# The turn order of a Taylor attention stage, the layout of its stack, and the engine of the keys' products

**Trace summary.** How to read it: one execution, slowest core, us unless ns; L and a number is a source line. 1 busy time by engine, 2 the same in 40 slices (tenths; PEclk the granted TensorE clock), 3 DMA queues, 4 the chain that set the end, 5 groups by cost and what they waited for, 6 DMA issues and landing times. The chain is left out here.

```text
span 2048.1 us, 55032 instructions; the slowest of 8 cores (2028.4 to 2048.1 us)
## 1 busy us (share of the span) xinstructions
PE 1712.4 (84%) x23836; PEld 1277.6 (62%) x23836; DVE 1440.2 (70%) x2397; ACT 843.8 (41%) x1306; POOL 521.5 (25%) x384
## 2 busy tenths in 40 slices
PE   5788888888888888768878779999585899999976
PEld 4667777777777777657778777877473233333333
DVE  5656666656666565469999975777767569999927
ACT  4333333333333333232222226455172357777761
POOL 3112222222221111037787753343300000000000
PEclk8999999999999999988999999999786569999988
DMA  7323423333333333120000000000025412322100
GB/s 181 58 53 56 66 58 59 64 53 64 64 63 57 54 54 54 29 88 1 1 1 1 1 19 1 1 1 1 1 109 151 85 20 46 54 40 41 20 1 11
DMA packets 121152, 91.22 MB, mean 45 GB/s; under 512 B 12856, under 2 KB 112832, under 8 KB 119360
## 3 DMA queue, kind: packets, MB, share of 16 engines
q1 hardware_dynamic: 120624, 86.81, 21.9%
q10 hardware_dynamic: 288, 0.89, 0.2%
HBM read 58.29 MB, written 29.10 MB: 43 GB/s over the span
## 5 line engine op out<-in xcount | busy, mean ns | idle before, releaser
L2049 DVE TENSOR_REDUCE soft_pm<-soft_ring 128x1 f32<-128x1024 f32 x256 | 310.5, 1223 | 64.6 <-PE soft_ring L2103 62.4
L2038 ACT ACTIVATE soft_pk<-soft_ring 128x1024 f32<-128x1024 f32 x256 | 260.2, 1025 | 144.7 <-PE soft_ring L2113 144.5
L581 ACT ACTIVATE tay_pk<-tay_sc 128x1024 f32<-128x1024 f32 x64 | 65.6, 1025 | 408.7 <-PE tay_ob L110 401.9
L377 POOL TENSOR_TENSOR tay_ka<-tay_lin 128x2048 f32<-128x2048 f32 x32 | 125.8, 3931 | 367.8 <-PE tay_jn L722 349.4
L2139 PE MATMUL soft_acc<-soft_pk,x_V 128*32 128x256 f32 x2048 | 175.6, 423 | 2.1 <-ACT soft_pk L2038 0.9
L402 DVE TENSOR_TENSOR tay_xnT_rest<-tay_ring,tay_xnT_high 128x256 fp32r<-128x256 f32 x32 | 13.6, 424 | 172.8 <-ACT tay_xnT_high L527 172.7
L110 PE MATMUL tay_jn<-tay_vt,tay_ka 128*32 128x65 f32 x3968 | 82.9, 221 | 39.6 <-DVE tay_S L476 22.9
L110 PE MATMUL tay_ob<-tay_vt,tay_pk 128*32 128x65 f32 x4096 | 84.3, 241 | 33.8 <-issue 33.7
L110 PEld LDWEIGHTS tay_jn<-tay_vt,tay_ka 128*32 128x32 f32 x3968 | 73.6, 110 | 57.2 <-issue 49.4
L2282 POOL MEMSET moe_before<- 128x64 f32 x1 | 0.2, 151 | 424.5 <-POOLq L2169 424.5
L101 PE MATMUL ffn_y<-f_wdT_high,ffn_hqT_high 128*128 128x256 f32 x192 | 67.6, 352 | 47.4 <-DVE ffn_hqT_rest L1093 46.8
(11 more groups left out here) (457 smaller groups left out, 4893.5 us busy)
## 6 DMA issues: line engine op xcount, KB each, us to landing
tay_stack<-pieces_of_qk SPq DMA_DIRECT2D x128, 128.0 KB, 4.4
soft_k<-k SPq DMA_DIRECT2D x72, 128.0 KB, 4.0
pieces_of_qk<-tay_compact_high SPq DMA_DIRECT2D x64, 128.0 KB, 2.1
pieces_of_qk<-tay_compact_rest SPq DMA_DIRECT2D x64, 128.0 KB, 2.0
tay_stack<-pieces_of_qk SPq DMA_DIRECT2D x128, 64.0 KB, 3.5
k<-pj_parts SPq DMA_DIRECT2D x16, 512.0 KB, 3.3
x_X<-in_x SPq DMA_DIRECT2D x3, 1024.0 KB, 15.2
soft_q<-q SPq DMA_DIRECT2D x93, 32.0 KB, 3.7
```

Source lines behind the costliest of these rows:

```text
L377: pool.tensor_tensor(ka[n % 2][:, :, :].rearrange("p h (d i) -> p h d i", i=F), lin[n % 3][:, 1, :, 0:F].unsqueeze(2).to_broadcast([P, H, ...
L581: act.activation(pk[:, half, :, :], sc[:, :, :], ACT.Square, bias=1.0).then_inc(squared, 1)
L2038: act.activation(pk[:, t % 2, 2 * half:2 * half + 2, :], ring[:, SLOT["sc", t, half], :, :], ACT.Exp).then_inc(exp_done, 1)
L2049: dve.tensor_reduce(pm[h % 2][:, qt, kb:kb + 1], ring[:, SLOT["max", h, qt, kb], :, :], axis=AX.XY, op=ALU.max).then_inc(max_done, 1)
```

**Old kernel.**

| | before |
|---|---|
| time, median of 3 runs | 2077.65 us (2045.78 to 2115.94) |
| time of the profiled execution | 2049.76 us |
| span of its slowest core | 2048.1 us (2028.4 to 2048.1 over the cores) |
| TensorE (PE) busy | 1712.4 us, 84% |
| VectorE (DVE) busy | 1440.2 us, 70% |
| ScalarE (ACT) busy | 843.8 us, 41% |
| GpSimd (POOL) busy | 521.5 us, 25% |

**Task.**

```python
q, k = (hidden @ W.T).reshape(b, l, 16, 16)       # 16 features a head
v    = (hidden @ Wv.T).reshape(b, l, 16, 64)
qf, kf = taylor_exp(q), taylor_exp(k)             # 1, x, and all products x_i * x_j
for each chunk:
    attn = (qf @ kf.T) * causal_mask
    num  = attn @ v + qf @ S
    den  = attn.sum(-1) + qf @ z
    y    = num / den
    S, z = S + kf.T @ v, z + kf.sum()
x = x + y @ Wo.T
```

**Patch.**

`TURN` begins with the turned x, the compact parts and the projection; the scores of the next tile (`sc`) come behind the outputs and the join of the same half. `STEPS` follows: in each half the state's addition comes ahead of the masking, and the queries' products come third. The keys' products go from GpSimd to VectorE, two tiles ahead, behind the last addition to the state. The copy of queries and keys in memory is laid out by the stack's rows, with 8 stores of a tile (4 before) and 8 loads with long contiguous rows.

```diff
--- before.py
+++ after.py
@@ -208,8 +208,7 @@
     UNITS = H + NG
     KC = H * F // P
     ROW_TILES, HALF_ROWS = 2, 64
-    Q_HIGH, K_REST, Q_REST, K_HIGH = range(4)
-    STORES, LOADS = 4, 4 * ROW_TILES
+    STORES, LOADS = 4 * KC, 4 * ROW_TILES
     JOINS = [(0, 7), (7, 14), (14, UNITS)]
     NJ = len(JOINS)
 
@@ -265,9 +264,9 @@
 
         READ = {"xT": (x_rest, 1), "qk": (qk_moved, 1), "v": (v_moved, NV), "bq": (q_moved, 1), "c": (c_rest, 1),
                 "a": (a_moved, NG), "yT": (y_rest, NY), "p": (x_done, 1)}
-        TURN = [("sc", 1, 0), ("xT", 3, 0), ("p", -1, 0), ("c", 2, 0), ("out", 0, 0), ("jn", 0, 0), ("a", 1, 0),
-                ("sc", 1, 1), ("a", 1, 1), ("out", 0, 1), ("jn", 0, 1), ("a", 1, 2), ("a", 1, 3), ("bq", 2, 0),
-                ("jn", 0, 2), ("qk", 3, 0), ("v", 3, 0), ("yT", 0, 0), ("v", 3, 1), ("yT", 0, 1)]
+        TURN = [("xT", 3, 0), ("c", 2, 0), ("p", -1, 0), ("out", 0, 0), ("jn", 0, 0), ("sc", 1, 0), ("a", 1, 0),
+                ("a", 1, 1), ("out", 0, 1), ("jn", 0, 1), ("sc", 1, 1), ("a", 1, 2), ("a", 1, 3), ("jn", 0, 2),
+                ("bq", 2, 0), ("qk", 3, 0), ("v", 3, 0), ("yT", 0, 0), ("v", 3, 1), ("yT", 0, 1)]
         ORDER = [(kind, i + lag, part) for i in range(-3, NT + 1) for kind, lag, part in TURN
                  if 0 <= i + lag < NT and not (kind == "jn" and i + lag == NT - 1)]
         RING = [item for item in ORDER if item[0] in READ]
@@ -332,31 +331,31 @@
                 def stack_up(n):
                     b = pieces_of_qk[n % 2]
 
-                    def store(which, half, t):
-                        rows = b[which * H * F:(which + 1) * H * F].rearrange("(c p) t -> p c t", p=P)
-                        sp.dma_start(rows, t[:, half, :, :].bitcast(F32)).then_inc(compact_out, 16)
-
-                    def fetch(r, s, first, count, to):
+                    def store(pair, w, t):
+                        for c in range(KC):
+                            some = slice(c * (P // (2 * F)), (c + 1) * (P // (2 * F)))
+                            sp.dma_start(b[pair, :, w, some, :].rearrange("q h t -> h q t"),
+                                         t[:, w, c, :].bitcast(F32)).then_inc(compact_out, 16)
+
+                    def fetch(r, s, to, rows):
                         row = r * HALF_ROWS + s * F
-                        rows = b[first * H * F:(first + count) * H * F].rearrange("(q r f) t -> r f q t", r=2, f=F)
-                        sp.dma_start(to[row:row + F].bitcast(F32), rows[r]).then_inc(stack_in, 16)
+                        sp.dma_start(to[row:row + F].bitcast(F32), rows).then_inc(stack_in, 16)
                     sp.wait_ge(c_moved, n + 1)
                     if n >= 2:
                         sp.wait_ge(stack_in, 16 * LOADS * (n - 1))
-                    store(Q_HIGH, 0, compact.high)
-                    store(K_HIGH, 1, compact.high)
+                    store(0, 0, compact.high)
+                    store(1, 1, compact.high)
                     sp.wait_ge(c_rest, n + 1)
-                    store(Q_REST, 0, compact.rest)
-                    store(K_REST, 1, compact.rest)
+                    store(0, 1, compact.rest)
+                    store(1, 0, compact.rest)
                     sp.wait_ge(compact_out, 16 * STORES * (n + 1))
                     if n >= 1:
                         sp.wait_ge(sc_ready, 2 * n)
-                    both = stack[:, :, :, :].rearrange("p w h t -> p (w h) t")
                     for r in range(ROW_TILES):
-                        fetch(r, 0, Q_HIGH, 1, stack[:, 0, :, :])
-                        fetch(r, 0, K_HIGH, 1, stack[:, 1, :, :])
-                        fetch(r, 1, Q_HIGH, 2, both)
-                        fetch(r, 2, Q_REST, 2, both)
+                        of = slice(r * F, r * F + F)
+                        for s in range(2):
+                            fetch(r, 0, stack[:, s, :, :], b[s, of, s, :, :])
+                            fetch(r, 1 + s, stack[:, :, :, :], b[s, of, :, :, :])
 
                 for i in range(-3, NT + 1):
                     if 0 <= i + 2 < NT:
@@ -367,20 +366,7 @@
             @block.gpsimd
             def _(pool):
                 make_constants(pool)
-
-                def key_products(n):
-                    pool.wait_ge(qk_moved, n + 1)
-                    if n == 0:
-                        pool.wait_ge(w_rest, 2)
-                    if n >= 2:
-                        pool.wait_ge(jn_ready, NJ * (n - 1))
-                    pool.tensor_tensor(ka[n % 2][:, :, :].rearrange("p h (d i) -> p h d i", i=F),
-                                       lin[n % 3][:, 1, :, 0:F].unsqueeze(2).to_broadcast([P, H, F // 2, F]),
-                                       windows(lin[n % 3], 1), ALU.mult).then_inc(ka_done, 1)
-
                 for i in range(-3, NT + 1):
-                    if 0 <= i + 1 < NT:
-                        key_products(i + 1)
                     normalize_piece(pool, i - TURNS - 1)
                     finish_piece(pool, i - TURNS - 1)
 
@@ -430,12 +416,15 @@
                     dve.tensor_tensor(t[:, :, :, D8:W], t[:, :, :, 0:F // 2], t[:, :, :, F // 2:F], ALU.mult
                                       ).then_inc(lin_done, 1)
 
-                def products(n):
-                    if n >= 1:
+                def products(n, part):
+                    t, out, done = lin[n % 3], (qa, ka[n % 2])[part], (qa_done, ka_done)[part]
+                    if n >= 1 and part == 0:
                         dve.wait_ge(a_ready, NG * n)
-                    dve.tensor_tensor(qa[:, :, :].rearrange("p h (d i) -> p h d i", i=F),
-                                      lin[n % 3][:, 0, :, 0:F].unsqueeze(2).to_broadcast([P, H, F // 2, F]),
-                                      windows(lin[n % 3], 0), ALU.mult).then_inc(qa_done, 1)
+                    if n >= 2 and part == 1:
+                        dve.wait_ge(jn_ready, NJ * (n - 1))
+                    dve.tensor_tensor(out[:, :, :].rearrange("p h (d i) -> p h d i", i=F),
+                                      t[:, part, :, 0:F].unsqueeze(2).to_broadcast([P, H, F // 2, F]),
+                                      windows(t, part), ALU.mult).then_inc(done, 1)
 
                 def keep_causal(n, half):
                     dve.wait_ge(squared, 2 * n + half + 1)
@@ -484,9 +473,10 @@
                     dve.wait_ge(x_done, n + 1)
                     dve.bn_stats(g.six[:, n, :], x)
 
-                STEPS = [(products, 1, ()), (rest_of_x, 3, ()), (add, -1, ()), (rest_of_compact, 2, ()),
-                         (scale, 0, (0,)), (keep_causal, 1, (0,)), (add_state, 0, (0,)), (norm, 4, ()),
-                         (scale, 0, (1,)), (keep_causal, 1, (1,)), (add_state, 0, (1,)), (add_state, 0, (2,)),
+                STEPS = [(rest_of_x, 3, ()), (rest_of_compact, 2, ()), (products, 1, (0,)), (add, -1, ()),
+                         (scale, 0, (0,)), (add_state, 0, (0,)), (keep_causal, 1, (0,)), (norm, 4, ()),
+                         (scale, 0, (1,)), (add_state, 0, (1,)), (keep_causal, 1, (1,)), (add_state, 0, (2,)),
+                         (products, 2, (1,)),
                          (last_products, 3, ()), (rest_of_y, 0, (0,)), (rest_of_y, 0, (1,))]
 
                 norm(0)
@@ -2499,7 +2489,7 @@
     g = Globals()
     k1 = nc.dram_tensor("k1", (D, NP, T), F32, kind="Internal").ap()
     q1 = nc.dram_tensor("q1", (D, NP, BLK), F32, kind="Internal").ap()
-    pieces_of_qk = nc.dram_tensor("pieces_of_qk", (2, 4 * H * F, P), F32, kind="Internal").ap()
+    pieces_of_qk = nc.dram_tensor("pieces_of_qk", (2, 2, 2 * F, 2, H // 2, P), F32, kind="Internal").ap()
     quantized = nc.dram_tensor("quantized", (len(weight_pieces()), P, D), F32, kind="Internal").ap()
     with Scope(nc, "all") as st:
         g.ident = st.sb("ident", [P, P])
```

**Forecast.** TensorE was taken to set the first stage's pace. Per tile, 3.2 us less holes, 0.3 more at the turn's end and 0.4 from the clock gave 95 us at most; 85 taken from 2050 gave 1965 us, range 1920 to 2010.

**Effect.** The kernel now needs 4.5% less time.

The kernel after takes 1991.88 us (median of 4 runs, 1945.84 to 2025.84) against 2064.52 us before (median of 4, 2045.78 to 2115.94): faster, with a ratio of 0.9554 and a 95% interval of 0.9464 to 0.9644. It stands beside 2049.76 us before.

A forecast was written before the change was run, and what follows sets the result against it.

The forecast's parts named there:

- the holes: TensorE's idle time in the first stage: 3.8 us a tile, of which 3.2 us were expected nearly gone.
- the clock: TensorE's granted clock in the first stage, 0.95, lowered after holes: its recovery should give back 0.4 us a tile.
- The holes have one main source: First stage: ScalarE's square waits 348.5 us in 53 waits for the outputs, holding up the turned x, VectorE and TensorE.
- The saving of a tile: First stage: 3.2 us less, 0.3 more at the turn's end, 0.4 back from the clock: 3.3 us in some 29 tiles.
- the first three holes: TensorE's waits ahead of joins, second outputs and turned products: 82.3 us, 3.2 us a tile, expected nearly gone.
- the turn's end: TensorE's hole ahead of the projection, waiting for the last y halves: stays or grows to 0.8 to 1 us.
- The keys' products on VectorE: The products moved from GpSimd add 2.28 us a tile to VectorE, behind the last addition, ahead of the last y halves.
- VectorE's load: VectorE's work a tile in the first stage: from about 16.3 to 18.6 us, under TensorE's 23.
- The strongest way to the slower side: A fuller VectorE delays the y halves over 4 us a tile, TensorE's holes reach 5 us: 2095 us; slower 0.05.
- The layout: Stores and loads of the stack have more than 10 us of slack in the new order; no gain counted.

**Why the prediction held, and which of its steps did not.**

The prediction was 1965 us (1920 to 2010) with a gain of 85 us, from TensorE's holes in the first stage; the kernel took 1991.88 us in the median and 1945.84 us in the profiled execution, 0.9554 of the time before (0.9464 to 0.9644), some 91 us less than 2050. The place, the sign and the sum were right. Of the terms, the holes were put too high and the clock too low; that they nearly cancel is luck.

**The main cause.** TensorE sets the pace of the first stage, and the two orders together, TensorE's and ScalarE's turn and VectorE's steps, take away the waits that made it stand still. With both orders alone the kernel ran at 0.9535 of the time before (0.9463 to 0.9608), the same as with the whole change. Between 100 and 700 us a tile of 128 tokens went from 26.6 to 23.4 us: 1.9 us fewer holes (3.88 to 1.95) and 1.2 us less busy time (22.70 to 21.50) for the same 540 products, at a granted clock of 1.00 instead of 0.95. Over all 31 steps between additions to x the profiled cores save 74 us, and the pipeline fills 10 us sooner (first addition to x at 76.0 us instead of 85.6), so the stage ends 84 us earlier there; in the median of the cores it is 90 us, 797.1 for 887.0. The spans of the profiled cores differ by 104 us. Some 20 us of that lie behind the stage, where nothing was changed: from the last addition to the end the core of before took 1166.0 us and that of after 1145.6, with a clock of 0.60 against 0.83 in one stretch of 100 us, and another core of before took 1140.8 us there. They are not counted as a gain of the change.

**"The holes have one main source": too strong.** The prediction blamed ScalarE's square, which stood ahead of the turned (transposed) x and waited for the outputs, 6.6 us each time in the mean. With the square's half of the scores moved alone, VectorE's wait for the turned x (5.8 us a tile) vanished, but the kernel ran at 0.984 (0.975 to 0.993): about a third of the gain. The holes came back ahead of the projection (28.8 us in 600 us of the trace, 13.7 before) and as waits of the second scores, 3.6 us a tile in all for 3.9 before. With TensorE's and ScalarE's new turn alone there was no gain, 0.999 (0.994 to 1.004): VectorE's old order masked first, so the addition that the third join (the last of the three state updates of a tile) waits for stood behind a mask that waited for a square, and TensorE lost 2.1 us a tile there. With VectorE's new steps alone the kernel was slower, 1.052 (1.036 to 1.067): VectorE then waited 8.0 us a tile for the turned x with the queries' products still behind it. Each order takes away one blockage and sets up another that the other order takes away. The prediction had named both moves, but not that either is worth little or less than nothing without the other.

**The saving of a tile: right as a sum, mis-sized in its terms.** The prediction had a tile of 26.9 us with 3.8 us of holes, and in the same stretch it is 26.6 with 3.9. It put the saving at 3.3 us: 3.2 us less of the first three holes, 0.3 more at the turn's end, 0.4 back from the clock. Measured were 3.1 us: 1.9 from all the holes and 1.2 from the clock. Of the 95 us that 29 such tiles would give, the prediction took 85. The 31 steps gave 74, since the last five steps of the stage, 21.7 us each before, did not get shorter (22.3 us); the sooner filling, which was not in the sum, gave 10.

**The first three holes "nearly gone": by three quarters.** Ahead of the joins (state updates), the second outputs (those of the second half of the heads) and the turned products TensorE stood 73.1 us in 600 us before (26.2, 28.3, 18.6), 3.2 us a tile, and 20.4 after (19.7, 0.5, 0.2), 0.8 us a tile: a fall of 2.4 us where 3.2 was expected. That VectorE's lateness made them holds for the second outputs too, where the profile names no releaser: each of the 23 waits of before ended 0.1 us after VectorE's scaling of the first outputs (`tay_y`). Ahead of the outputs' other products 10.5 us came up anew (0.1 before), 0.4 us a tile. Most of what is left waits for no engine; the last section has more on these pauses.

**The clock: more than forecast.** Some tenths were expected (0.4 us); it was 1.2 us a tile. Windows of the kernel before show it (start, end and length in us, busy us of TensorE's products, its weight loads, VectorE, ScalarE and GpSimd with the number of instructions, granted clock, DMA share, GB/s):

```profile
405.00:409.40 4.40, 1.93 (x24) 1.36 (x16) 3.48 (x11) 1.80 (x4) 0.62 (x1) 1.00 0.41 115
409.40:413.40 4.00, 3.94 (x140) 3.84 (x144) 2.94 (x6) 0.00 (x0) 0.83 (x2) 0.57 0.24 69
413.40:417.00 3.60, 2.93 (x80) 2.37 (x72) 2.88 (x5) 2.90 (x5) 0.52 (x1) 1.00 1.20 129
```

After 4.4 us in which TensorE was busy for 1.93, the granted clock was 0.57 for the next 4 us, that is, mostly at the lower of its levels, 1.2 and not 2.4 GHz. The 64 products of the second outputs took 1.91 us there and those of the first outputs, a few us earlier, 1.13. With the whole change the clock is 1.00 throughout 100 to 700 us. So such holes were paid twice, and where they lie matters: with the first half of the scores moved alone 3.6 us of holes a tile were left of 3.9, but the clock rose from 0.95 to 0.99, and most of that kernel's saving was busy time (22.7 to 22.0 us a tile). The Trainium skill, "TensorE: Matmul & The Clock Gate", section "HAM oscillation — how this bites in real kernels", describes a kernel in which a wait recurs in every tile and TensorE starts each tile at the lower clock. The holes here, 1.1 and 1.4 us around the 4.4 us above, are shorter than the waits there; the trace agrees in that the clock fell again and again, to the lower level 16 times in the 600 us before and not once in those after.

**The keys' products on VectorE: no price, no gain.** Expected was 2.28 us more on VectorE and a hole at the turn's end that stays or grows to 0.8 to 1 us. The products take 2.29 us, and the hole came to 0.7 us a tile (9.6 and 7.4 us in 600 us, ahead of the turned x and of the projection), for 0.6 before. Moved alone they left the time as it was, 0.998 (0.993 to 1.004). What the prediction did not see: the old place had a hidden cost. The products ran 3.9 us on GpSimd, and VectorE's last products, beside them, took 1.35 us; they take 0.42 us without. VectorE's load rose from 16.3 to 17.6 us a tile (61% of 26.6, 75% of 23.4), by 1.3 us, and not to 18.6. The strongest way to the slower side, VectorE's load delaying the y halves by over 4 us a tile, did not come: TensorE's waits for them were 13.7 us in 600 us before and 17.0 after.

**The layout: nothing to gain, as expected, and not quite free.** Alone it gave 1.008 (1.003 to 1.013), with 7.0 us of TensorE's waits for the stack in the old turn, where the scores stand first, and with the first addition to x at 96.6 us instead of 88.3 in the median of the cores. In the new turn no wait for the stack is left in the list. Its worth together with the new turn was not measured apart; both orders without it, 0.9535, and the whole change, 0.9554, can't be told from each other.

**What to carry to other kernels.**

Where engines work through fixed lists, look in the list of waits for an instruction that waits long and has work behind it that another engine lacks, then ask what each engine's new order will wait for next: moves on two engines can be worth nothing (0.999) or cost 5% (1.052) one by one and gain close to 5% together (0.9535). Where the busiest engine's clock falls behind its holes, as here to 0.95 in the mean, price these at more than their length. Where a part of a change does not lie on the path, it shows nothing when run alone, so run the parts apart before a gain is put down to all of them.

**What the runs showed of the hardware.**

**GpSimd and VectorE slow each other.** VectorE's product of 256 elements took 1349 ns in the median beside GpSimd's product of 2048, and 419 ns with GpSimd's product moved to VectorE and nothing else changed. These are the rows before (minimum, median, maximum in ns) and GpSimd's in its place:

```profile
L430 DVE TENSOR_TENSOR tay_lin<-tay_lin x23: 426/1349/1370, 100.4 to 684.9; 128x256 f32<-128x256 f32 x23
```

```profile
418.20 3.90 POOL L377 TENSOR_TENSOR tay_ka<-tay_lin 128x2048 f32<-128x2048 f32 x1 [4.28 <-PE tay_jn L722]
...
421.04 1.34 DVE L430 TENSOR_TENSOR tay_lin<-tay_lin 128x256 f32<-128x256 f32 x1 [0.70 <-ACT tay_lin L542]
```

VectorE's 1.34 us end at 422.4, some 0.3 us after GpSimd's product does. The other way round, GpSimd's product of 256 elements took 619 ns before, and 2540 ns in the median after, where it starts beside VectorE's queries' products, as at 145.47 us, 0.24 us behind them. The row after:

```profile
L792 POOL TENSOR_TENSOR tay_piece<-tay_piece,tay_inv x18: 2433/2540/2542, 145.5 to 545.3; 128x256 f32<-128x256 f32 x16, 128x192 f32<-128x192 f32 x2
```

The Trainium skill, "GPSIMD Engine Reference", section "1. Specifications", states that the two share their interfaces to SBUF and contend when VectorE's instruction has two inputs there, as both of these have; both rows agree.

**Pauses that go with the loading of instructions.** After the change, TensorE's largest waits, 18.3 us in 22 and 10.8 us in 16, lie ahead of or inside groups of small products and have no releaser among the engines; one split a join of 56 products after 45, for 0.66 us. The packets of the DMA queue q8, of kind `instruction`, in the same trace tell more. Between 100 and 700 us TensorE has 40 such pauses of 0.3 us or more, 31.4 us in all or 1.2 us a tile, and each ends 1.2 to 1.6 us after a packet of 16 KB of that queue ended; 7% of the stretch lies so behind a packet. The queue has 190 packets in the run, one for 251 of TensorE's products and weight loads. So TensorE seems to wait there for its own instructions, and most of the 1.9 us of holes left in a tile would be that; no run tried it.
